# Attention's residual: added by GpSimd from a copy, or by TensorE in the projection's own bank

**Profiler page.** How to read it: one execution, slowest core, us unless ns; L and a number is a source line. 1 busy time by engine, 2 the same in 40 slices (tenths; PEclk the granted TensorE clock), 3 DMA queues, 4 the chain that set the end, 5 groups by cost and what they waited for, 6 DMA issues and landing times. The chain is left out here.

```text
span 1200.2 us, 24179 instructions
## 1 busy us (share of the span) xinstructions
PE 865.7 (72%) x7376; PEld 606.4 (51%) x7376; DVE 862.2 (72%) x1691; ACT 730.8 (61%) x1257; POOL 406.7 (34%) x456
## 2 busy tenths in 40 slices
PE   2883997679999776999990096676599998393008
PEld 1342675456666575788880043344277676131008
DVE  4999775256666574899990788867967776677894
ACT  3983543657777514888870178533378787277773
POOL 0000001256565347778877000000756664000000
PEclk9985898979999957999995597578799999597558
DMA  9910000110100004655531400000101100000002
GB/s 321 385 44 0 1 0 28 48 38 24 45 21 22 20 28 118 191 166 165 168 104 52 142 1 0 0 1 19 31 24 44 43 22 2 0 0 1 0 0 70
DMA packets 60304, 71.68 MB, mean 60 GB/s; under 512 B 6081, under 2 KB 39297, under 8 KB 60098
## 3 DMA queue, kind: packets, MB, share of 16 engines
q1 hardware_dynamic: 55088, 59.99, 16.5%
q0 software_dynamic: 4992, 10.36, 2.5%
q10 hardware_dynamic: 146, 0.36, 0.1%
HBM read 30.58 MB, written 30.02 MB: 50 GB/s over the span
## 5 line engine op out<-in xcount | busy, mean ns | idle before, releaser
L1029 DVE TENSOR_REDUCE attention<-psum 128x16 f32<-128x1232 f32 x64 | 92.3, 1442 | 101.2 <-PE psum L1160 101.2
L1109 ACT ACTIVATE attention<-psum 128x512 f32<-128x512 f32 x192 | 111.0, 595 | 37.3 <-PE psum L1167 36.8
L963 POOL MEMSET attention<- 128x3072 f32 x2 | 5.3, 2660 | 337.0 <-POOLq L480 187.0
L1426 POOL DMA_INDIRECT sorted_y<-experts x92 | 109.2, 1187 | 30.1 <-issue 21.3
L1167 PE MATMUL psum<-pack,attention 128*128 128x128 f32 x768 | 113.7, 285 | 6.8 <-ACT attention L1109 1.5
L1183 PE MATMUL psum<-attention 128*32 128x128 f32 x3072 | 112.2, 279 | 6.4
L1090 ACT ACTIVATE attention<-attention 128x1232 f32<-128x1232 f32 x64 | 78.8, 1232 | 44.9 <-DVE attention L1032 44.8
L1167 PEld LDWEIGHTS psum<-pack,attention 128*128 128x128 f32 x768 | 84.0, 143 | 30.6 <-issue 16.9
L1032 DVE TENSOR_TENSOR attention<-psum,attention 128x1232 f32<-128x1232 f32 x64 | 92.3, 1442 | 2.9
L1183 PEld LDWEIGHTS psum<-attention 128*32 128x32 f32 x3072 | 74.1, 109 | 38.3 <-ACT attention L1109 24.4
L1409 POOL DMA_INDIRECT sorted_h<-experts x64 | 67.7, 1057 | 39.3 <-DVE experts L1497 20.1
(11 more groups left out here) (336 smaller groups left out, 2277.4 us busy)
## 6 DMA issues: line engine op xcount, KB each, us to landing
sorted_h<-time_mix SPq DMA_DIRECT2D x65, 264.0 KB, 3.9
experts<-sorted_h SPq DMA_DIRECT2D x23, 264.0 KB
experts<-in_w_moe SPq DMA_DIRECT2D x23, 260.0 KB
experts<-in_w_moe SPq DMA_DIRECT2D x23, 256.0 KB, 3.1
attention<-attention SPq DMA_DIRECT2D x16, 154.0 KB
attention<-kv SPq DMA_DIRECT2D x16, 154.0 KB
pack<-in_pack SPq DMA_DIRECT2D x1, 2364.5 KB, 12.8
x_norm<-sorted_y SPq DMA_DIRECT2D x4, 512.0 KB, 5.5
```

Of the source, the lines that this page charges most:

```text
L1029: dve.tensor_reduce(by_group(mx[:, n % 2].unsqueeze(2))[:, :, :, 0], scores, AX.X, ALU.max).then_inc(d.sem, 1)
L1109: act.activation(pT[:, k], bank(4 + (NK * n + k) % 2), ACT.Copy).then_inc(af.sem, 1)
L1426: pool.indirect_dma_start(sorted_y, bass.IndirectOffsetOnAxis(dest[:, n, j:j + 1], 0), y_rows[:, n % YB, j, :], None).then_inc(stored[p], 16)
```

**Old kernel.**

- Time, median of 3 runs: 1206.57 us (1205.72 to 1206.7)
- Time of the profiled execution: 1202.04 us
- Its span in the trace: 1200.2 us
- TensorE busy (products): 865.7 us (72%)
- VectorE busy: 862.2 us (72%)
- ScalarE busy: 730.8 us (61%)
- GpSimd busy: 406.7 us (34%)

**Computes.**

```python
x = x + _L0_xattn_ref(_layernorm(x), ctx_1024, ctx_1024, Wq, bq, Wk, bk, Wv, bv, Wo, bo)
...
q = (queries @ Wq.T + bq).reshape(N, L, H, -1)          # 16 heads of 8 channels
sm = jnp.einsum('nlhd,nshd->nlhs', q, k) / math.sqrt(D)
sm = jax.nn.softmax(sm, axis=-1)
attn = jnp.einsum('nlhs,nshd->nlhd', sm, v)
return attn.reshape(N, L, H * D) @ Wo.T + bo            # added to x by the caller
```

**Modification.** Before, ScalarE copies the projection's bank into a buffer `y`, and GpSimd adds `y` to `x`. After, TensorE writes `x` into the projection's place by a product of the identity with `x` (`start=True, stop=False`), adds the projection to it, and ScalarE copies the sum straight over `x`. GpSimd's add, its semaphore and the buffer `y` are gone, and VectorE takes the statistics of a sequence one step earlier (four steps behind instead of five).

```diff
-    oT, y = (xl[:, rest + i * 2 * T:rest + (i + 1) * 2 * T].rearrange("p (q t) -> p q t", q=2) for i in range(2))
+    oT = xl[:, rest:rest + 2 * T].rearrange("p (q t) -> p q t", q=2)
...
-            def add(it, n, final=False):
-                x = mem.x[:, batch(it, n), :].rearrange("p a c -> p (a c)")
-                pool.wait_ge(ay.sem, ay.done(it, f"y{n}"))
-                pool.wait_ge(gb.sem, gb.done(it, "bias"))
-                pool.tensor_tensor(x, x, y[:, n % 2], ALU.add).then_inc(gx.sem, 1)
-
-            skewed(pool, NIT, NB, (0, masked), ("turn", lambda it: query_lows(it, 0)), (-3, add))
+            skewed(pool, NIT, NB, (0, masked), ("turn", lambda it: query_lows(it, 0)))
...
             def stats(it, n, final=False):
-                dve.wait_ge(gx.sem, gx.done(it, f"x{n}"))
+                dve.wait_ge(ay.sem, ay.done(it, f"y{n}"))
                 take_stats(dve, mem, it, n)
...
-            skewed(dve, NIT, NB, (-2, weighed), (-5, stats), (1, first))
+            skewed(dve, NIT, NB, (-2, weighed), (-4, stats), (1, first))
...
             def outputs(it, n, final=False):
                 act.wait_ge(eo.sem, eo.done(it, f"out{n}"))
-                act.wait_ge(gx.sem, n_of(gx, it, "x", n - 2))
-                act.activation(y[:, n % 2], bank(6 + n % 2)[:, 2 * T:2 * T + C], ACT.Copy).then_inc(ay.sem, 1)
+                act.activation(mem.x[:, batch(it, n), :].rearrange("p a c -> p (a c)"), bank(6 + n % 2)[:, 2 * T:2 * T + C], ACT.Copy).then_inc(ay.sem, 1)
...
             def project(it, n, final=False):
 
+                out = bank(6 + n % 2)[:, 2 * T:2 * T + C]
+                pe.wait_ge(gb.sem, gb.done(it, "bias"))
                 pe.wait_ge(dm.sem, dm.done(it, f"o{n}"))
-                pe.matmul(bank(6 + n % 2)[:, 2 * T:2 * T + C], oT[:, n % 2], mem.mat(f"oT{layer}"), start=True, stop=True).then_inc(eo.sem, 1)
+                pe.matmul(out, mem.mat("ident"), mem.x[:, batch(it, n), :].rearrange("p a c -> p (a c)"), start=True, stop=False)
+                pe.matmul(out, oT[:, n % 2], mem.mat(f"oT{layer}"), start=False, stop=True).then_inc(eo.sem, 1)
```

More of the change, by code:

```diff
@@ L922, in attention_block @@
     ay = steps("act_out_copy", " ".join(f"y{n}" for n in range(NB)))
-    gx = steps("pool_add", " ".join(f"x{n}" for n in range(NB)))
     g = steps("pool", " ".join(f"hi{n} km{n} vm{n}" for n in range(NB)))
@@ L960, in _ @@
             pool.sem_inc(gl.sem, gl.credit())
-            pool.sem_inc(gx.sem, gx.credit())
             pool.memset(v_rows[:, :, :, :, :], 0.0).then_inc(cleared, 1)
```

**Predicted.** The prediction took the TensorE-ScalarE exchange in every step of both loops as the bound, not GpSimd. It summed 7.4 + 4.5 - 2 to about +10 us, forecasting 1216 us, range 1206 to 1223 us.

**After the run.** Slower: a run takes 0.66% more time than it did.

The kernel after took 1214.02 us (median of 4 runs, 1213.76 to 1214.11), the kernel before 1206.14 us beside it (1205.53 to 1206.7). The ratio is 1.0066, 95% interval 1.0051 to 1.0082: slower by about 7.9 us.

What follows compares the result with a forecast made beforehand.

Steps and rivals of the forecast that it cites:

- TensorE has room, ScalarE's copy has none: Ahead of the projection: TensorE idles 0.28 us before the transposes behind it, while ScalarE's copy starts right at the projection's end.
- 0.23 us for two more TensorE instructions: Ahead of the projection: the added second pair of TensorE instructions costs about 0.23 us, estimated from the projection pair's 0.39 us.
- The whole 0.23 us in each step of the first attention, 7.4 us: First attention: the projection's later end passes whole through ScalarE's copy to the sums and next scores, in 32 steps.
- The removal of GpSimd's add shortens the step by nothing, as GpSimd does not set the pace: Both loops: the TensorE-ScalarE exchange sets the pace, so removing GpSimd's 0.457 us add gains nothing per step.
- 0.14 us in each step of the second attention, 4.5 us: Second attention: the third transpose also holds the last copy, some 0.1 us of slack, leaving 0.14 us a step.
- 2 us at the ends of the blocks: Block ends: removing the add saves perhaps 1 us each, where the last sequence's copy, add and statistics run alone.
- The forecast of about 10 us: Whole kernel: slower by 7.4 us in the first attention plus 4.5 in the second, minus 2 at the block ends.
- The strongest way to the other side: Both loops: slack absorbs the copy's lateness, GpSimd delivers masked keys early, only block ends count; about 1204 us.

**Why the prediction was right, and where its sizes were off.**

**The cause.** The change made the kernel slower by 7.9 us because TensorE's product of the identity stands ahead of the projection. It makes the projection end 0.22 us later in each of the 64 steps; ScalarE's copy of the projection waits for it, and the copies of the next two transposes stand behind that copy in ScalarE's order, so TensorE's weighted sums and with them the next scores come later. Four runs show it. The same product added to the kernel before, with GpSimd's add still there, took 1213.37 us against 1205.69 us for the kernel before beside it. The same product put instead at the head of the weighted sums, where TensorE otherwise waits for ScalarE, took 1206.64 us. The changed kernel without the product, which leaves the residual out, took 1201.33 us. And the changed kernel with ScalarE's copy of the projection moved behind the copy of the second transpose took 1198.67 us, 7 us less than the kernel before.

**TensorE has room, ScalarE's copy has none: right.** TensorE was busy for 134.39 of 140 us in the first attention, which looks full, and a product in its wait cost nothing that could be told. The Trainium skill, PSUM — Partial Sum Buffer, section Engine vs sequencer instructions, states that the queues of ScalarE, VectorE and GpSimd are strictly first in, first out. This case's traces agree: with the projection late, ScalarE stood idle for 0.29 us while the second transpose had already been in its bank, and only the moved copy took it first.

**0.23 us for two more TensorE instructions: right.** It was estimated from the pair's 0.39 us, and the projection ended 0.22 us later.

**The whole 0.23 us in each step of the first attention, 7.4 us: too large.** With the product alone added to the kernel before, the 31 steps of that loop grew by 5.3 us. The loop has four turns of 8 sequences; the first and the last are unrolled, the two between are a counted loop. In the unrolled turns a step grew by 0.13 us, from 5.02 to 5.15 us. The prediction let the last copy wait for the third transpose in the second attention only. It did so in the first as well: the two copies took 1.17 us together before and 1.08 us after, because the last one no longer had to wait, and this took up 0.09 of the 0.22 us. The rows of before held the sign of it: two copies that take 1.08 us back to back took 1.17 us there. In the counted turns the whole 0.22 us did arrive, from a mean of 5.11 to 5.33 us a step: there the next scores waited for GpSimd's masked keys, which come behind ScalarE's copy of the projection and the add, and not for the copies of the transposes. With the whole change the loop grew by 4.18 us, for the reason in the next paragraph.

**The removal of GpSimd's add shortens the step by nothing, as GpSimd does not set the pace: wrong in the counted turns.** There the way from ScalarE's copy through GpSimd's add to the masked keys ended last before the change: TensorE's loads stood idle for some 0.3 to 0.4 us ahead of nearly all next scores, with the keys finished just before, where 0.20 us pass after. With the add gone and no product in its place, the two loops took 296.53 us against 298.46 us before, and a step of the counted turns 5.03 instead of 5.11 us and 4.48 instead of 4.57 us. With the product, they took 308.29 us while the add stayed, and 305.70 us with the whole change. So the product cost 9.8 us in the loops, and the other parts of the change gave 2.6 us back. That is a net figure. ScalarE's copy straight into `x` begins 0.13 us after the projection's end in the counted turns, against 0.03 us in the unrolled ones, and the step after the change is 5.26 us in the one and 5.15 us in the other; this part of the change seems to cost 0.1 us a step there, but it was not tried alone.

**0.14 us in each step of the second attention, 4.5 us: right as a sum, by luck.** The product alone made that loop 4.5 us longer. But the step grew by 0.13 us in the unrolled turns and by 0.20 us in the counted ones (4.57 to 4.77 us), and not evenly by 0.14 us. With the whole change the loop grew by 3.06 us. These sums come from one profile of each kernel, and the second step of this loop alone lasted from 5.71 to 6.23 us over six profiles, in no order that follows the kernels, so some tenths of them are not the change's.

**2 us at the ends of the blocks: wrong.** From the last maximum to the end of the last statistics it was 10.84 us before and 10.73 us after, in both blocks: 0.11 us each. The last sequence does lose the add (0.45 us) but it gains the product, whose end is waited for there too: 0.97 us ahead of ScalarE's last copy where 0.79 us were before.

**The sum.** 9.8 us by the product, 2.6 us back in the loops and 0.2 us back at the ends make 7.0 us; 7.9 us were measured, with an interval from 6.2 to 9.9 us (0.51% and 0.82% of 1206 us). The forecast of about 10 us came from one term too large by 2.1 us, 2.6 us that it put at nothing, and a credit too large by 1.8 us; the last took away part of the error of the other two. The strongest way to the other side, a lateness absorbed by slack while the keys come early, took place in part: 0.09 us of slack in a step of the unrolled turns and the earlier keys, not enough to turn the sign.

**What to carry to other kernels.**

An engine's busy share says little about what an added instruction costs; its place does. Look at what the instruction delays first, and at what stands behind that in the next engine's queue: here the same product cost 9.8 us ahead of a result that another engine waits for, and 0.6 us in a wait. Where an in-order engine drains several results, try the copy whose source comes late behind those whose sources are ready; here that took 11.4 us off the two loops. And an engine with much idle time, as GpSimd with 92 us ahead of its add, can still be the one that ends last: here by about a tenth of a microsecond in half of the steps.

**What was not expected.**

The changed order of ScalarE's copies did not only undo the 7.9 us, it went 7.0 us under the kernel before. The loops account for 4.2 us of this. In the middle two turns of the first attention, where addresses come from the loop's counter, the step was, apart from the seams of the turns, 4.95 to 4.97 us with that order, against 5.07 to 5.19 us before and 5.25 to 5.27 us after the change; in the last turn, which is unrolled, it was 5.02 us both before and with that order. Down to 5.03 us, the step in these turns without add and product, the earlier keys account for it. Why the order brings more was not tried. The other 2.8 us lie outside the loops, where profiled executions differ by as much without a change, and are left open.

In the counted turns the copy of the sum began 0.13 us after the projection's end (968.26 to 968.39), in the unrolled ones 0.03 us (399.87 to 399.90). Its address there comes from a register, which the copy into `y` did not need, and the trace has a register operation of 55 ns for each of those 32 copies. The kernel before with the product added, which still copies into `y`, began that copy after 0.03 us in the counted turns too (969.38 to 969.41), so the address is the difference that I see. Without the product the late start went into the slack ahead of the third transpose (5.03 us a step in the counted turns, 5.02 us in the unrolled ones of the first attention). With the product no slack is left, and the step after the change is 5.26 against 5.15 us there, and 4.65 against 4.53 us in the second attention. By that the address costs about 0.1 us in each of the 32 steps of the counted turns, 3 us in all: an estimate, as it was not tried alone. A copy into a fixed buffer would not have it, but would need the add again.
